# Second experts in units of 512 tokens with one silu operation; first experts with the exact number of results

## The diff under test

The second experts take a block of 512 tokens as one unit, and units alternate between the two sides of PSUM by their number. Silu is one ScalarE operation, so that VectorE makes three operations for a unit. In the first experts GpSimd goes over whole groups of 8, then over the 1 to 8 results that are left, one by one, from a buffer of their own; the added results are gone. VectorE computes the two counts in four small operations. In the involution five semaphores become one that counts steps.

```diff
@@ first experts, GpSimd @@
-        groups = (count(pool, 0, ENTRIES, MAX_TILES) + OUTS - 1) // OUTS
+        groups, left = count(pool, 2, ENTRIES // OUTS - 1, MAX_TILES // OUTS), count(pool, 3, 1, OUTS)
         with pool.Fori(SENT_EARLY // OUTS, groups) as j:
             for k in range(OUTS):
                 send(pool, j, k)
-        pool.sem_inc(result_free, OUTS)
+        pool.sem_inc(last_free, 1)
+        with pool.Fori(0, left) as i:
+            wait_apart(pool, out_ready, groups * OUTS + i + RING + 1, env.passed)
+            pool.indirect_dma_start(env.yt, bass.IndirectOffsetOnAxis(ap=token[:, OUTS:OUTS + 1], axis=0), result[:, OUTS, :], None,
+                                    bounds_check=TOKENS - 1, oob_is_err=False).then_inc(last_stored, 16)
+            pool.wait_ge(last_stored, i * 16 + 16)
+            pool.sem_inc(last_free, 1)
@@ first experts, VectorE @@
-        with dve.Fori(early, total) as i:
+        groups, left = count(dve, 2, ENTRIES // OUTS - 1, MAX_TILES // OUTS), count(dve, 3, 1, OUTS)
+        with dve.Fori(early, groups * OUTS) as i:
             tile(i)
-        for k in range(OUTS - 1):
-            i = total + k
-            dve.wait_ge(result_free, i + 1)
-            dve.tensor_scalar(token[:, bass.ds(i % OUTS, 1)], env.lane, 0.0, float(TOKENS), ALU.mult, ALU.add).then_inc(out_ready, 1)
+        with dve.Fori(0, left) as i:
+            tile(groups * OUTS + i, i)
@@ tables of the first experts, VectorE @@
+                link(dve.tensor_scalar(left, total[0:1, :], -1.0, None, ALU.add))
+                link(dve.tensor_scalar(groups, left, OUTS.bit_length() - 1, None, ALU.arith_shift_right))
+                link(dve.tensor_scalar(left, left, OUTS - 1, None, ALU.bitwise_and))
+                link(dve.tensor_scalar(left, left, 1, None, ALU.add))
@@ second experts @@
-    sig, u, h = ([x[:, k:k + UNIT1] for k in (c, c + UNIT1)] for x, c in ((y_rows, 0), (y_rows, 2 * UNIT1), (sq, 0)))
+    sig, u, h = y_rows, rs, sq
-    A, B, spread_w, y = ([D[i][:, q * HALF:q * HALF + UNIT1] for q in range(2)] for i in range(4))
+    A, B, spread_w, y = D
+    def side(buf, i):
+        return buf[:, bass.ds(i % 2 * HALF, HALF)]
@@ second experts, TensorE @@
-        def unit(j, q, g, following, n_following):
-            pe.wait_ge(G["mid_ready"], j * 3 + 1)
-            second = products(following, q, n_following)
-            pe.wait_ge(G["mid_ready"], j * 3 + 2)
-            second()
-            pe.wait_ge(G["mid_ready"], j * 3 + 3)
-            pe.wait_ge(G["x_done"], j + 1)
-            pe.matmul(y[q], env.w2[:, g, :], h[q][:, :], start=True, stop=True).then_inc(G["down_ready"], 1)
-            spread(following, q, n_following)
+        def up(i, g, n):
+            pe.wait_ge(G["mid_ready"], i * 2 + 1)
+            pe.matmul(side(A, i), env.w1[:, g, :], block(XN, n), start=True, stop=True).then_inc(G["up_ready"], 1)
+            pe.wait_ge(G["mid_ready"], i * 2 + 1)
+            pe.matmul(side(B, i), env.w3[:, g, :], block(XN, n), start=True, stop=True).then_inc(G["up_ready"], 1)
+            pe.wait_ge(G["mid_ready"], i * 2 + 2)
+            pe.matmul(side(spread_w, i), env.spread[:, g, :], block(WT, n), start=True, stop=True).then_inc(G["up_ready"], 1)
+
+        def unit(i, g, following, n_following):
+            up(i + 1, following, n_following)
+            pe.wait_ge(G["mid_ready"], i * 2 + 6)
+            pe.wait_ge(G["x_done"], i + 1)
+            pe.matmul(side(y, i), env.w2[:, g, :], side(h, i), start=True, stop=True).then_inc(G["down_ready"], 1)
@@ second experts, ScalarE @@
+        act.preload_act_table_set("silu_and_others")
         act.wait_ge(G["served_ready"], 1)
...
-                act.activation(s[:, :], A[q], ACT.Exp, scale=-1.0).then_inc(G["sig_steps"], 1)
-                act.activation(s[:, :], s[:, :], ACT.Ln, bias=env.ones32[:, 0:1], scale=1.0).then_inc(G["sig_steps"], 1)
-                act.activation(s[:, :], s[:, :], ACT.Exp, scale=-1.0).then_inc(G["sig_steps"], 1)
+            act.wait_ge(G["up_ready"], i * 3 + 1)
+            act.activation(side(sig, i), side(A, i), ACT.Silu).then_inc(G["sig_steps"], 1)
@@ second experts, VectorE @@
+        dve.sem_inc(G["mid_ready"], 4)
...
-            dve.tensor_tensor(u[q][:, :], sig[q][:, :], A[q], ALU.mult).then_inc(G["mid_ready"], 1)
-            dve.tensor_tensor(u[q][:, :], u[q][:, :], B[q], ALU.mult).then_inc(G["mid_ready"], 1)
-            dve.tensor_tensor(h[q][:, :], u[q][:, :], spread_w[q], ALU.mult).then_inc(G["mid_ready"], 1)
+            dve.tensor_tensor(side(u, i), side(sig, i), side(B, i), ALU.mult).then_inc(G["mid_ready"], 1)
+            dve.tensor_tensor(side(h, i), side(u, i), side(spread_w, i), ALU.mult).then_inc(G["mid_ready"], 1)
-        def unit_pair(i, n, n_before):
-            middle(i, 0)
-            if n_before is not None:
-                add(i * 2 - 1, 1, n_before)
-            middle(i, 1)
-            add(i * 2, 0, n)
+            middle(first)
+            if n_before is not None:
+                add(first - 1, n_before)
             with maybe_loop(dve, first + 1, final + 1) as i:
-                unit_pair(i, (i - first) % BLOCKS, (i - first - 1) % BLOCKS)
+                middle(i)
+                add(i - 1, (i - first - 1) % BLOCKS)
```

More of the change, by code:

```diff
@@ L56 @@
 STEPS1 = 17
-UNIT1 = BLOCK // 2
 GATE_AT = (3, 4, 6, 7)
@@ L440, in experts0 @@
     stored, ready = [sem(f"m0_stored{k}") for k in range(LANDINGS)], sem("m0_ready")
+    last_stored, last_free = sem("m0_last_stored"), sem("m0_last_free")
     rows = view(RING * ROW).rearrange("p (k c) -> p k c", k=RING)
@@ L446, in experts0 @@
     hh, hl = ([view(H0, F16) for e in range(2)] for n in ("hh", "hl"))
-    part, result, token = view(C), view(OUTS * C).rearrange("p (k c) -> p k c", k=OUTS), view(OUTS, U32)
+    part, result, token = view(C), view((OUTS + 1) * C).rearrange("p (k c) -> p k c", k=OUTS + 1), view(OUTS + 1, U32)
     hidden = [[env.psum[e][:, h * HALF:h * HALF + H0 // 2] for h in range(2)] for e in range(2)]
@@ L645, in experts_vector, with tile @@
         take(1)
-        def tile(i):
+        def tile(i, last=None):
             low(i + 1, 0, 0)
@@ L654, in tile @@
             dve.wait_ge(part_ready, i + 2)
-            dve.wait_ge(result_free, i + 1)
-            out = bass.ds(i % OUTS, 1)
+            if last is None:
+                dve.wait_ge(result_free, i + 1)
+                out = bass.ds(i % OUTS, 1)
+            else:
+                dve.wait_ge(last_free, last + 1)
+                out = slice(OUTS, OUTS + 1)
             dve.tensor_copy(token[:, out], gate(i, 2))
@@ L1096, in later_tables @@
                 dve.scalar_tensor_tensor(table[:, 1:2], table[:, 1:2], lane2, inside, ALU.add, ALU.mult).then_inc(counted, 1)
+                groups, left = env.totals[:, 2:3], env.totals[:, 3:4]
+                link(dve.tensor_scalar(left, total[0:1, :], -1.0, None, ALU.add))
+                link(dve.tensor_scalar(groups, left, OUTS.bit_length() - 1, None, ALU.arith_shift_right))
+                link(dve.tensor_scalar(left, left, OUTS - 1, None, ALU.bitwise_and))
+                link(dve.tensor_scalar(left, left, 1, None, ALU.add))
             residual(0)
@@ L1214, in chunks @@
             body(n)
-    def unit_cols(buf, n, q):
-        return buf[:, bass.ds(n * BLOCK + q * UNIT1, UNIT1)]
+    def side(buf, i):
+        return buf[:, bass.ds(i % 2 * HALF, HALF)]
     def group_steps(engine):
@@ L1233, in store @@
         count = sp.value_load(sends[0:1, 0:1], min_val=FIRST_IMAGES, max_val=IMAGES)
-        wait_apart(sp, G["x_done"], last * 2 + 2, env.passed)
+        wait_apart(sp, G["x_done"], last + 2, env.passed)
         with sp.Fori(0, count) as n:
@@ L1331, in tensor @@
+        def unit(i, g, following, n_following):
[3 more added lines that the diff above has]
+            pe.matmul(side(y, i), env.w2[:, g, :], side(h, i), start=True, stop=True).then_inc(G["down_ready"], 1)
+        up(0, 0, 0)
         for g, (first, final) in enumerate(group_steps(pe)):
             with maybe_loop(pe, first, final) as i:
-                step(i, g, g, (i - first + 1) % BLOCKS)
@@ L1334, in tensor @@
-            step(final, g, min(g + 1, G1 - 1), 0)
+                unit(i, g, g, (i - first + 1) % BLOCKS)
+            unit(final, g, min(g + 1, G1 - 1), 0)
     def norm(act, m, q):
@@ L1364, in scalar @@
         with act.Fori(0, last) as i:
-            for q in range(2):
-                j, s = i * 6 + q * 3, sig[q]
-                act.wait_ge(G["up_ready"], j + 1)
-                act.activation(s[:, :], A[q], ACT.Exp, scale=-1.0).then_inc(G["sig_steps"], 1)
-                act.wait_ge(G["sig_steps"], j + 1)
-                act.activation(s[:, :], s[:, :], ACT.Ln, bias=env.ones32[:, 0:1], scale=1.0).then_inc(G["sig_steps"], 1)
-                act.wait_ge(G["sig_steps"], j + 2)
-                act.activation(s[:, :], s[:, :], ACT.Exp, scale=-1.0).then_inc(G["sig_steps"], 1)
```

(48 more changed lines are left out.)

10 lines of the change are left out of this document (removed).

## The computation

```python
# first experts: the best 2 of 8, H = 512; dispatched by pairs of experts
logits = x_flat @ W_router
topk_p, topk_i = jax.lax.top_k(jax.nn.softmax(logits, axis=-1), 2)
...
    h = jax.nn.relu(x_flat @ W1[e] + b1[e])
    out = out + combine[:, e:e + 1] * (h @ W2[e] + b2[e])

# second experts: 8 of 16, MOE_DIM = 64, each expert takes its first CAP = 256 tokens
w, idx = _gate(x2, gate_w, gate_b)
...
h = jax.nn.silu(jnp.einsum('ecd,edm->ecm', xb, w1)) * jnp.einsum('ecd,edm->ecm', xb, w3)
yb = jnp.einsum('ecm,emd->ecd', h, w2)
```

## Where the time went without the edit

| what | value |
| --- | --- |
| median of 3 runs (lowest to highest) | 1173.37 us (1169.5 to 1174.52) |
| the profiled execution's own time | 1174.4 us |
| its span | 1172.6 us |
| busy share PE, PEld, DVE, ACT, POOL | 87%, 60%, 77%, 66%, 48% |
| first experts: tiles (1160 matmuls of L544, 8 each); scatters | 145; 152 |
| PE idle between first experts and involution | 19.79 us, until a load of expert_out |
| second experts: half units (VectorE operations of L1478) | 32 |
| PEclk in 1105 to 1110, 1110 to 1115, 1115 to 1120 us | 0.50, 0.60, 1.00 |
| PE busy, DVE busy in 1130 to 1140 us | 9.99, 8.77 us |
| mean of one DVE operation of L1478, L1481, L1485, L1489 | 416, 421, 421, 416 ns |

### One profiled run, no edit

The page is one execution under the profiler, slowest core; times in us unless marked ns, Lnnn a source line. Parts: engine busy times, 40 slices in busy tenths (PEclk is TensorE's granted clock), DMA queues, the critical chain, the costliest instruction groups (busy, mean ns, idle before and its releaser), DMA issues. The chain is left out here.

```text
span 1172.6 us, 34488 instructions
## 1 busy us (share of the span) xinstructions
PE 1024.1 (87%) x9800; PEld 707.4 (60%) x9800; DVE 904.3 (77%) x2105; ACT 778.9 (66%) x2031; POOL 566.7 (48%) x442
## 2 busy tenths in 40 slices
PE   7957698898499999999999999837999999997498
PEld 2322254444299999999999999813434434433364
DVE  4669768878667777777787787706999999997687
ACT  6866399998467777777777777626656666663275
POOL 0014127657646533333333333355789889899100
PEclk9989899999789999999999999969999999999599
DMA  7200023321223211111111111121554464443000
GB/s 229 71 0 0 3 86 107 98 74 49 63 70 101 75 47 46 48 45 46 41 42 40 40 44 42 39 82 36 147 118 105 114 142 109 108 108 90 20 1 37
DMA packets 64928, 80.98 MB, mean 69 GB/s; under 512 B 10362, under 2 KB 50958, under 8 KB 64705
## 3 DMA queue, kind: packets, MB, share of 16 engines
q1 hardware_dynamic: 51552, 46.93, 13.9%
q0 software_dynamic: 13280, 32.73, 11.1%
HBM read 36.57 MB, written 28.88 MB: 56 GB/s over the span
## 5 line engine op out<-in xcount | busy, mean ns | idle before, releaser
L592 ACT ACTIVATE Y<-ps 128x256 f16<-128x256 f32 x584 | 223.7, 383 | 127.5 <-PE ps L546 93.8
L489 POOL DMA_INDIRECT expert_out<-Y x152 | 149.5, 983 | 273.1 <-DVE Y L658 241.6
L638 DVE SCALAR_TENSOR_TENSOR Y<-ps,Y 128x256 f16<-128x256 f32 x584 | 241.5, 422 | 45.2 <-ACT Y L592 36.6
L1628 POOL TENSOR_TENSOR XN<-XN 128x1024 f32<-128x1024 f32 x96 | 231.1, 2407 | 37.4 <-DVE XN L1882 30.8
L526 PE MATMUL ps<-Y,weights 128*128 128x128 f16 x1168 | 212.9, 220 | 6.3 <-DVE Y L638 5.8
L527 PE MATMUL ps<-Y,weights 128*128 128x128 f16 x1168 | 212.8, 220 | 0.0
L530 PE MATMUL ps<-Y,weights 128*128 128x128 f16 x1168 | 212.8, 220 | 0.0
L544 PE MATMUL ps<-weights,Y 128*128 128x128 f16 x1160 | 210.1, 220 | 0.0
L545 PE MATMUL ps<-weights,Y 128*128 128x128 f16 x1160 | 210.1, 220 | 0.0
L546 PE MATMUL ps<-weights,Y 128*128 128x128 f16 x1160 | 210.0, 219 | 0.0
L1882 DVE SCALAR_TENSOR_TENSOR XN<-ps,iv_w2b,WT 128x1024 f32<-128x1024 f32 x128 | 159.9, 1278 | 17.5 <-PE ps L1689 16.0
(11 more groups left out here) (322 smaller groups left out, 2119.8 us busy)
## 6 DMA issues: line engine op xcount, KB each, us to landing
X<-XN POOLq DMA_DIRECT2D x30, 512.0 KB, 4.5
Y<-dispatched SPq DMA_DIRECT2D x152, 65.5 KB
X<-x SPq DMA_DIRECT2D x16, 512.0 KB, 4.5
XN<-expert_out SPq DMA_DIRECT2D x16, 512.0 KB, 4.2
out<-X SPq DMA_DIRECT2D x16, 512.0 KB, 3.0
Y<-w_moe SPq DMA_DIRECT2D x8, 512.0 KB
expert_out<-Y POOLq DMA_INDIRECT x152, 2.2
dispatched<-d_rows,slot POOLq DMA_INDIRECT x128, 2.4
```

The lines of the kernel that those rows point to most:

```text
L489: pool.indirect_dma_start(env.yt, bass.IndirectOffsetOnAxis(ap=token[:, k:k + 1], axis=0), result[:, k, :], None, bounds_check=TOKENS - 1, ...
L592: act.activation(hh[e][:, part_cols[h]], hidden[e][h], ACT.Relu).then_inc(hi_ready[e], 1)
L638: dve.scalar_tensor_tensor(hl[e][:, cols], hidden[e][h], 0.0, hh[e][:, cols], ALU.max, ALU.subtract).then_inc(h_split[e], 1)
L1628: pool.tensor_tensor(pool_sum[q][:, :, :], pool_part[0][:, :, :] if k == 1 else pool_sum[q][:, :, :], pool_part[k][:, :, :], ALU.add).then ...
```

## Expected

PE was to bound the second experts' stage, on the path that sets the end. From 1173.4 us, 8.5 at the first experts' end and 10 in that stage gave 1154.9, predicted as 1155 us, range 1149 to 1161.

## On the chip

Change in run time: -1.3%.

| | before | after |
| --- | --- | --- |
| median (lowest to highest) | 1173.93 us (1169.5 to 1174.52, 4 runs) | 1157.13 us (1155.3 to 1159.58, 4 runs) |
| ratio to before | | 0.9873, 95% interval 0.9854 to 0.9891 |
| own time, span of the profiled execution | 1174.4, 1172.6 us | 1156.59, 1154.8 us |
| scatters of the first experts' results | 152 | 145 |
| PE idle between first experts and involution | 19.79 us | 10.89 us |

The change saved 16.8 us at the median, and 17.8 us between the two profiled spans. The first lines are POOL's timeline at the end of the first experts in the changed kernel (start us, us, engine, line, operation, idle time before it).

A forecast was written before the change was run, and what follows sets the result against it.

The forecast's parts named there:

- The end of the first experts, forecast -8.5 us: End of first experts: seven empty scatters go, -9.0 us; new loops and four small VectorE operations give back about 0.5.
- one leftover has nothing to wait for: End of first experts: 145 = 18 x 8 + 1 results leave one over, so GpSimd waits for no earlier leftover.
- The new loops were to give back 0.5 us: End of first experts: new loops and four small VectorE operations cost about 0.5 us of the 9.0 saved.
- The second experts, forecast 52.6 us for 62.8: Last stage: PE bounds it; 46.7 us for units and look-ahead, 4 half clock, 0.9 last addition, 1 branches; -10 us.
- about level before: Old second experts near their full-clock end: PE and DVE about level, with four operations of 0.42 us for 256 tokens.
- What the forecast laid to the unit: Second experts: for 512 tokens VectorE makes three operations of 0.69 us, 2.1 us, against PE's 2.8 us.
- off the path: Second experts: silu costs ScalarE less than three operations, off the path that sets the end.
- The strongest way to the other side: Second experts: look-ahead misses the longer chain, units run serially, stage 80 us and more, end near 1183; slower 0.02.
- The sum had 18.5 us: Whole kernel: 8.5 us from the first experts' end and 10 from the second experts, 1173.4 to 1154.9 us.
- some 8 us: Start of the second experts: half clock lasted some 8 us before the change and adds 4 us to the new stage.
- 1 us for branches: Second experts: 1 us of the forecast stage of about 52.6 us goes for branches.

## Afterwards

### Why the prediction was right, and what it missed

The main cause of the 16.8 us saved is twofold. The seven empty scatters, 1.29 us each, no longer delay the end of the first experts (PE's idle time there fell from 19.79 to 10.89 us). In the second experts VectorE makes three operations for a piece of work instead of four, so that TensorE sets the pace (the stage fell from 62.84 to 51.84 us). With the first experts' part alone the kernel took 1166.99 us, with the second experts' part alone 1164.42, with both 1157.13, against 1172 to 1174 before.

**The end of the first experts, forecast -8.5 us.** The step was: seven scatters at 1.29 us go, and one leftover has nothing to wait for. PE's idle time fell by 8.90 us. The new loops were to give back 0.5 us; the last steps of the phase show nothing of it (4.12 us from the last scatter to the next phase, 4.15 before). The next phase began 9.87 us earlier, but 0.85 of that is not the change's: the last real scatter came earlier by that much, and its place differs from one execution to another by up to 2.8 us. The step rested on there being one leftover. With two empty leftovers added to the new loop, each cost 3.6 to 3.8 us instead of 1.29, because the one buffer comes free only when the scatter has landed, and the kernel took 1168.47 us.

**The second experts, forecast 52.6 us for 62.8.** It took 51.84 us, and 53.53 in another execution. The forecast terms hold: 0.86 us for a float32 product of 512 columns at full clock, 0.69 us for a VectorE operation, 2.79 us for a unit on TensorE, and TensorE as the bound. One reading was off: the forecast called TensorE and VectorE about level before. Its own terms give 1.68 us for VectorE's four operations against 1.40 for TensorE's matmuls, and the rows 1.76 in the mean against 1.40. VectorE bound the old stage, and TensorE's full busy time was an effect of modelled ends: it made 82 matmuls in 20 us and could make 100. The Trainium skill, in "VectorE: DVE Perf Modes", section "The TRN2 errata", gives (N + 151) / 0.96 ns for a float32 tensor_tensor addition. The trace agrees, for the additions and the products alike: 424 ns by that for N = 256, where the rows have 0.42 us, and 691 ns for 512, where they have 0.69.

**What the forecast laid to the unit was not the unit's.** It took the operation of 512 columns as part of the gain. Halves of 256 tokens with silu as one operation and three VectorE operations gave 1157.2 us, the same as the changed kernel, and gave TensorE its full rate (100 matmuls of 256 columns in 20 us, for 82 before). Units of 512 with the old three and four operations gave 1170.61 us and a stage of 64.87 us, longer than before. The fall from four operations to three is what counts: with halves of 256 tokens, the old four and only one of the three ScalarE operations kept, the stage took 65.43 us. Silu does more than save ScalarE time off the path, since it is what takes the fourth VectorE operation away.

**The strongest way to the other side** was that the look-ahead of one unit would not cover the longer chain. In the changed kernel it does. In units of 512 with the old operations it showed, mildly: 3.58 us for a unit instead of 2.79, VectorE waiting 1.12 us for the third ScalarE operation.

**What was missed.** The sum had 18.5 us and the measurement 16.8, inside the range. Both main terms came out somewhat larger than forecast (8.9 for 8.5 and 11.0 for 10), and losses outside the sum took more than that back, so part of the nearness is luck. First, the clock: in the profiled execution it fell to half amid the 32 routing matmuls ahead of the stage, which took 5.86 us instead of 3.72. This cost 2.1 us between the two parts, while the forecast took all that lies between them as unchanged. The clock was then back at full sooner in the stage, 3.8 us into it instead of 8.9, where the forecast had "some 8 us" at half again. That gave about 1.4 us back, so the net loss is some 0.7 us. The Trainium skill, in "TensorE: Matmul & The Clock Gate", section "What's actually happening", says that the number of slow matmuls at a kernel's start differs from run to run of one kernel. No run here shows that of one kernel: both profiled executions of the changed kernel had the long time, 5.86 and 6.13 us. The same 32 matmuls took 3.72 us in other kernels whose code is alike up to that point. Second, the first image of the involution took 0.8 us more, 0.55 of them where the clock rose later than before, relative to its work. Third, and inside the stage, a pause of 2.1 us behind the first unit's products, while TensorE and VectorE each load eight group bounds into registers; the forecast had 1 us for branches. With each bound loaded only when its group begins, the pause was gone and the stage took 50.59 us. The kernel took 1155.45 us, at a ratio (0.9856) that is not clear of the changed kernel's.

What stays open is why the clock falls amid the routing matmuls in some executions. Open too is why, with one ScalarE operation instead of three, VectorE's third product started 0.61 us behind its second instead of 0.51, which makes most of the 4.1 us by which that stage was longer.

### What to carry to other kernels

Count the instructions of the bounding engine in a fixed stretch, not its busy time: TensorE showed 19.70 us busy of 20 where VectorE held it at 80% of its rate, and 20.00 where nothing did. Add up an engine's starts, not its durations: four operations of 0.42 us took 1.76 us, since a dependent one starts up to 0.56 us behind the one that it reads. Where one engine sets the pace, take an operation off it before making the pieces larger; larger pieces with the same operations only lengthened the chain (1170.61 us for 1166.99). Padding to a whole group costs its slots at the end of a phase, but a loop with one buffer, which replaces it, costs a landing for each leftover. An estimate from the rows: a leftover takes at least 3.6 us where a tile takes 2.9, and each empty result that is spared gives 1.29, so the loop pays while few are left. No run had more than one real leftover.

### What the runs showed of the hardware

- A clock at full is no gain while the engine then waits. With added matmuls the stage's first products ran at 2.4 GHz, but the kernel took 1157.83 us, because TensorE then paused for 3.72 us. With each group bound also loaded only when its group begins, that wait was gone and the kernel took 1153.53 us.
- The clock can fall while PE's rows show it busy all the time: it went to half amid 32 float32 matmuls of 16 columns, at 11 matmuls in a microsecond. In four executions it also fell again for 3.4 us early in the last stage, shortly behind a pause of PE of 1.9 to 3.7 us; in three of these it had risen only 3.4 us before.
- The load of the silu table took 1.28 us, once, in a wait of ScalarE. The Trainium skill, in "ScalarE: Activation LUTs", section "What ACT_TABLE_LOAD costs", has about 1283 ns for the load, and the trace agrees.
- Eight register loads and what goes with them kept VectorE idle for 5.15 us ahead of the last stage's first product, in a row that names no wait. That was with added matmuls and the clock at full. With the same matmuls and one load ahead of the first unit its idle time was 2.66 us and ended at a matmul.
